# A wider band with fewer passes, thresholds moved on ScalarE, and a later place for the next logits in a top-p graph kernel

## The diff under test

The passes go from 7 to 4 in step 0 and from 10 to 8 in step 1 (4 of them on ScalarE, as before), and the fetch goes from 8 values out of two halves to 32 values out of eight parts; `floor`, the largest of the parts' eighth values, bounds what was surely seen. ScalarE moves its own threshold with short activations on one column, so `move_t` is gone from GpSimd. In step 1 the next logits are taken after `threshold`, ahead of `keep_by_count`, no longer between two passes.

```diff
-    PASSES = (7, 10)
+    PASSES = (4, 8)
     LEVELS = 4
-    TAKE = (5, 8)
+    TAKE = (3, 8)
+    WIN, PARTS = 32, 8
...
-        v8, cum8, w8 = cols[:, 32:40], cols[:, 40:48], cols[:, 48:56]
-        mx8 = cols[:, 56:56 + NCH]
-        v16 = cols[:, 64:80]
+        v_win, cum_win, w_win = cols[:, 32:32 + WIN], cols[:, 64:64 + WIN], cols[:, 96:96 + WIN]
+        best = cols[:, 64:64 + 8 * PARTS]
+        mx8 = cols[:, 128:128 + NCH]
+        floor = cols[:, 135:136]
...
-            def move_t(i, par):
-
-                for k in range(LEVELS):
-                    step_up = ratio(k + 1)
-                    pool.wait_ge(sums_made, (i - 1) * LEVELS + k + 1)
-                    nc.gpsimd.tensor_tensor(pool_mass, signs[par], t_of[par], ALU.mult)
-                    if k == 0:
-                        nc.gpsimd.tensor_tensor(pool_goal, S_part[par][0], S_part[par][1], ALU.add)
-                        pool.drain()
-                        nc.gpsimd.tensor_scalar(pool_goal, pool_goal, P_TOP, 0.0, ALU.mult, ALU.add)
-                    pool.drain()
-                    nc.gpsimd.tensor_scalar(pool_mass, pool_mass, 0.5, above_t[par], ALU.mult, ALU.add)
-                    pool.drain()
-                    nc.gpsimd.tensor_scalar(pool_mass, t_of[par], N / 2, pool_mass, ALU.mult, ALU.add)
-                    pool.drain()
-                    nc.gpsimd.tensor_scalar(pool_up, pool_mass, pool_goal, step_up - 1 / step_up, ALU.is_ge, ALU.mult)
-                    pool.drain()
-                    nc.gpsimd.tensor_scalar(t_of[par], pool_up, 1 / step_up, t_of[par], ALU.add, ALU.mult)
-                    pool.drain()
-                    nc.gpsimd.tensor_scalar(minus_t[par], t_of[par], -1.0, 0.0, ALU.mult, ALU.add).then_inc(t_moved, 1)
...
-            move_t(1, 1)
             pool.wait_ge(gb_in, 32)
             with pool.Fori(0, T // 2 - 1) as j:
-                move_t(j * 2 + 2, 0)
                 finish(j * 2)
-                move_t(j * 2 + 3, 1)
                 finish(j * 2 + 1)
...
             def level(i, par, k):
 
+                step_up = ratio(k + 1)
+                mean, spread = (step_up + 1 / step_up) / 2, (step_up - 1 / step_up) / 2
                 if k == 0:
                     act.wait_ge(exp_made, 2 * (T + i + 1))
-                else:
-                    act.wait_ge(t_moved, (i - 1) * LEVELS + k)
+                    nc.scalar.activation(act_goal, S_part[par][0], ACT.Identity, bias=S_part[par][1])
+                nc.scalar.activation(half_t, minus_t[par], ACT.Copy, scale=-0.5)
+                act.drain()
+                if k == 0:
+                    nc.scalar.activation(act_goal, act_goal, ACT.Copy, scale=-P_TOP)
+                    act.drain()
+                nc.scalar.activation(short, half_t, ACT.Identity, bias=act_goal, scale=float(N))
                 nc.scalar.activation(unread[:, :], E[par][:, 0:N], ACT.Relu, bias=minus_t[par], accum_out=above_t[par])
                 act.drain()
-                nc.scalar.activation(unread[:, :], E[par][:, 0:N], ACT.Sign, bias=minus_t[par],
-                                     accum_out=signs[par]).then_inc(sums_made, 1)
+                nc.scalar.activation(unread[:, :], E[par][:, 0:N], ACT.Sign, bias=minus_t[par], accum_out=signs[par])
+                act.drain()
+                nc.scalar.activation(short, signs[par], ACT.Identity, bias=short, scale=half_t)
+                act.drain()
+                nc.scalar.activation(factor, short, ACT.Sign, bias=above_t[par])
+                act.drain()
+                nc.scalar.activation(factor, factor, ACT.Copy, bias=mean, scale=spread)
+                act.drain()
+                nc.scalar.activation(minus_t[par], minus_t[par], ACT.Copy, scale=factor)
+                act.drain().then_inc(t_moved, 1)
...
-            def eight_below(par):
+            def window_below(par):
 
                 c, e = col, E[par]
                 for h, (a, b) in enumerate(((0, HALF), (HALF, N))):
                     nc.vector.scalar_tensor_tensor(out=masked[:, 0:b - a], in0=e[:, a:b], scalar=c["hi"], in1=e[:, a:b],
                                                    op0=ALU.is_le, op1=ALU.mult, accum_out=c["tmp"] if h == 0 else c["tmp2"])
                     dve.drain()
-                    nc.vector.max(v16[:, 8 * h:8 * h + 8], masked[:, 0:b - a])
+                    width = HALF * 2 // PARTS
+                    for k in range(PARTS // 2):
+                        m = h * (PARTS // 2) + k
+                        nc.vector.max(best[:, 8 * m:8 * m + 8], masked[:, k * width:min(b - a, (k + 1) * width)])
                     dve.drain()
-                nc.vector.max(v8, v16)
                 nc.vector.tensor_tensor(c["mass_hi"], c["tmp"], c["tmp2"], ALU.add)
-                dve.drain()
+                nc.vector.tensor_reduce(floor, best.rearrange("p (m k) -> p m k", k=8)[:, :, 7], AX.X, ALU.max)
+                for k in range(WIN // 8):
+                    v8 = v_win[:, 8 * k:8 * k + 8]
+                    nc.vector.max(v8, best)
+                    if k < WIN // 8 - 1:
+                        dve.drain()
+                        nc.vector.match_replace(best, v8, best, -1.0)
+                        dve.drain()
                 nc.vector.tensor_tensor(c["mass_hi"], S[par], c["mass_hi"], ALU.subtract)
...
+                nc.vector.tensor_scalar(c["v_star"], c["tmp"], v_win[:, WIN - 1:WIN], floor, ALU.max, ALU.max)
...
+                nc.vector.tensor_tensor(c["gap"], floor, c["v_star"], ALU.is_ge)
                 dve.drain()
 
                 nc.vector.tensor_tensor(c["up"], c["tmp"], c["tmp2"], ALU.add)
-                nc.vector.tensor_scalar(c["far"], c["tmp"], 2.0, None, ALU.is_lt)
-                dve.drain()
-                nc.vector.scalar_tensor_tensor(out=flags[:, 0:1], in0=c["up"], scalar=9.0, in1=c["far"],
+                nc.vector.tensor_scalar(c["far"], c["tmp"], 2.0, c["gap"], ALU.is_lt, ALU.max)
...
-                    nc.vector.tensor_scalar(c["t"], t_of[par], 1.0, None, ALU.mult)
+                    nc.vector.tensor_scalar(c["t"], minus_t[par], -1.0, None, ALU.mult)
...
-                eight_below(par)
+                window_below(par)
                 threshold(par)
                 if s == 1:
+                    between(PASSES[1])
                     keep_by_count(par)
```

More of the change, by code:

```diff
@@ L103, in build_top_p_gnn @@
         rstd = stdev[:, 0:T]
-        cols = sb("cols", [P, 80], f32)
+        cols = sb("cols", [P, 136], f32)
         flag_i = sb("flag_i", [P, 1], i32)
@@ L114, in build_top_p_gnn @@
         rinv = [cols[:, 28 + i:29 + i] for i in range(2)]
-        v8, cum8, w8 = cols[:, 32:40], cols[:, 40:48], cols[:, 48:56]
-        mx8 = cols[:, 56:56 + NCH]
-        v16 = cols[:, 64:80]
+        v_win, cum_win, w_win = cols[:, 32:32 + WIN], cols[:, 64:64 + WIN], cols[:, 96:96 + WIN]
+        best = cols[:, 64:64 + 8 * PARTS]
+        mx8 = cols[:, 128:128 + NCH]
+        floor = cols[:, 135:136]
         flags = sb("flags", [P, 32], f32)
         flagsT = stdev
-        st6, moments = w8[:, 0:6], cols[:, 30:32]
+        st6, moments = w_win[:, 0:6], cols[:, 30:32]
         more_cols = sb("more_cols", [P, 22], f32)
@@ L124, in build_top_p_gnn @@
         above_t, signs = [[more_cols[:, 4 + 2 * k + i:5 + 2 * k + i] for i in range(2)] for k in range(2)]
-        t_of, minus_t = [[more_cols[:, 8 + 2 * k + i:9 + 2 * k + i] for i in range(2)] for k in range(2)]
-        pool_goal, pool_mass, pool_up = [more_cols[:, 12 + k:13 + k] for k in range(3)]
+        minus_t = [more_cols[:, 8 + i:9 + i] for i in range(2)]
+        act_goal, half_t, short, factor = [more_cols[:, 10 + k:11 + k] for k in range(4)]
         adj_part = [more_cols[:, 15 + h:16 + h] for h in range(2)]
@@ L154, in build_top_p_gnn @@
         max_made, exp_made, mask_made = sem("max_made"), sem("exp_made"), sem("mask_made")
-        sums_made, t_moved = sem("sums_made"), sem("t_moved")
+        t_moved = sem("t_moved")
         turned, hi_made, hi_taken = sem("turned"), sem("hi_made"), sem("hi_taken")
@@ L735, in take_logits @@
                 if s == 1:
-                    nc.vector.memset(t_of[par], BOTTOM * ratio(0))
                     nc.vector.memset(minus_t[par], -BOTTOM * ratio(0))
@@ L785, in threshold @@
                 c = col
-                nc.vector.tensor_tensor_scan(cum8, v8, v8, c["mass_hi"], ALU.add, ALU.max)
+                nc.vector.tensor_tensor_scan(cum_win, v_win, v_win, c["mass_hi"], ALU.add, ALU.max)
                 dve.drain()
-                nc.vector.tensor_scalar(w8, cum8, c["goal"], None, ALU.is_ge)
+                nc.vector.tensor_scalar(w_win, cum_win, c["goal"], None, ALU.is_ge)
                 dve.drain()
-                nc.vector.tensor_tensor(cum8, w8, v8, ALU.mult)
+                nc.vector.tensor_tensor(cum_win, w_win, v_win, ALU.mult)
                 dve.drain()
-                nc.vector.tensor_reduce(c["tmp"], cum8, AX.X, ALU.max)
```

(20 more changed lines are left out.)

## The program it belongs to

```python
for s in range(2):
    logits = (Xa @ W1) @ W2 @ (Xa @ W3).T
    # per row: sort, softmax, keep values while the cumulated mass ahead of them is < 0.9
    A = softmax(where(kept, logits, -inf))
    Xf = R @ Xf            # R: adj + eye, rows divided by their sums
    Xa = A @ Xa
    Z = Z + Xf @ U1[s] + Xa @ U2[s]
out = x + layernorm(h + Z) * gamma + beta
```

## Where the time went without the edit

| what | value |
|---|---|
| median time, 3 runs | 4305.0 us |
| the profiled execution: span | 4301.1 us (the times of the executions: 4302.53 to 4305.1) |
| VectorE busy | 3139.2 us, 73% |
| TensorE busy | 3043.8 us, 71% |
| ScalarE busy | 1776.8 us, 41% |
| GpSimd busy | 1243.2 us, 29% |
| `light_pass` on VectorE (L744) | 342 times, 3714 ns each |
| flagged entries into `keep_by_count` (L901) | 27: the 26 tiles of step 1 and one of step 0, at 1782.5 us |
| mean granted TensorE clock | 0.852 |

### One profiled run, no edit

The page is one execution under the profiler, slowest core; times in us unless marked ns, Lnnn a source line. Parts: engine busy times, 40 slices in busy tenths (PEclk is TensorE's granted clock), DMA queues, the critical chain, the costliest instruction groups (busy, mean ns, idle before and its releaser), DMA issues.

```text
span 4301.1 us, 47315 instructions
## 1 busy us (share of the span) xinstructions
PE 3043.8 (71%) x13600; PEld 1523.8 (35%) x13650; DVE 3139.2 (73%) x4955; ACT 1776.8 (41%) x2456; POOL 1243.2 (29%) x1437
## 2 busy tenths in 40 slices
PE   4379999999999999654655767555657566755676
PEld 3244444444444444322222323222323232322332
DVE  4588788788878878528787767868677766787672
ACT  3344444444444544233443434343434443444431
POOL 3201000100000100012434544444533445334451
PEclk6689999999999999876877888777878878877788
DMA  4212112212221222140100001000000100001000
GB/s 156 66 42 84 66 69 73 77 64 73 77 73 61 76 75 69 53 157 1 41 24 24 24 33 40 24 24 24 27 30 24 40 24 28 29 27 37 24 25 33
DMA packets 101745, 217.20 MB, mean 50 GB/s; under 512 B 25524, under 2 KB 42164, under 8 KB 94897
## 3 DMA queue, kind: packets, MB, share of 16 engines
q1 hardware_dynamic: 101552, 215.44, 14.7%
HBM read 136.17 MB, written 79.23 MB: 50 GB/s over the span
## 4 chain that ended last, share of the span: by engine, by line
issue 37%; POOLq 21%; PE 19%; DVE 14%; POOL 4%; DMA 1%; another core or an unknown queue 1%; ACT 1%; SPq 1%; DVEq 1%; ACTq 0%
DVE masked L744 7%; POOLq L444 6%; POOLq L413 4%; POOLq L415 2%; PE pZ L1014 2%; PE pL L1049 2%; PE pT L1059 2%; PE pA L1076 2%; PE pA L1077 2%; PE pA L1078 2%; PE pR L1077 2%; PE pR L1078 2%; PE pR L1076 2%; POOL more_cols L436 2%; POOLq L446 2%
## 5 line engine op out<-in xcount | busy, mean ns | idle before, releaser
L744 DVE SCALAR_TENSOR_TENSOR masked<-E,cols 128x3327 bf16<-128x3327 f32 x342 | 1270.2, 3714 | 22.0 <-issue 0.5
L553 ACT ACTIVATE ring<-pT 128x512 f16<-128x512 f32 (+1 forms) x546 | 307.1, 566 | 1071.3 <-PE pT L1059 1071.3
L1059 PE MATMUL pT<-ident,E 128*128 128x128 f32 x1352 | 240.9, 313 | 659.7 <-DVE cols L942 600.3
L1076 PE MATMUL pA<-XA,ring 128*128 128x512 f16 x1352 | 532.6, 394 | 0.0
L1077 PE MATMUL pA<-XA,ring 128*128 128x512 f16 x1352 | 530.2, 392 | 0.0
L1078 PE MATMUL pA<-XA,ring 128*128 128x512 f16 x1352 | 527.1, 390 | 0.0
L1049 PE MATMUL pL<-K,qs 128*128 128x512 bf16 (+1 forms) x1042 | 301.0, 439 | 281.2 <-DMA qs<-q_dram 232.3
L408 POOL TENSOR_TENSOR more_cols<-more_cols 128x1 f32<-128x1 f32 x100 | 186.5, 1865 | 1066.8 <-ACT unread L542 1066.8
L730 DVE TENSOR_SCALAR_CACHE_REDUCE E<-pL 128x512 f32<-128x512 f32 (+1 forms) x364 | 230.5, 653 | 350.3 <-PE pL L1049 346.2
L540 ACT ACTIVATE unread<-E,more_cols 128x3327 uint8<-128x3327 f32 x100 | 307.1, 3071 | 364.5 <-POOL more_cols L422 363.7
L1059 PEld LDWEIGHTS pT<-ident,E 128*128 128x128 f32 x1352 | 189.2, 161 | 747.0 <-issue 528.9
(11 more groups left out here) (176 smaller groups left out, 5031.8 us busy)
## 6 DMA issues: line engine op xcount, KB each, us to landing
AD<-rt_dram SPq DMA_DIRECT2D x26, 1664.0 KB, 6.9
AD<-in_adj_dram SPq DMA_DIRECT2D x25, 1663.5 KB
rt_dram<-ring SPq DMA_DIRECT2D x156, 256.0 KB, 2.0
zt<-h_plus_z SPq DMA_DIRECT2D x52, 256.0 KB, 2.7
h_plus_z<-XN SPq DMA_DIRECT2D x26, 256.0 KB, 2.1
xa_next<-xah SPq DMA_DIRECT2D x26, 256.0 KB, 2.0
h_plus_z<-zt SPq DMA_DIRECT2D x26, 256.0 KB, 2.1
XA<-xa_next SPq DMA_DIRECT2D x2, 3328.0 KB, 20.6
```

Source lines behind the costliest of these rows:

```text
L553: nc.scalar.activation(ring[slot][:, 0:m, 0:P], pT[bank][:, 0:m, :], ACT.Copy).then_inc(hi_made, 1)
L744: nc.vector.scalar_tensor_tensor(out=choice[:, 0:N], in0=E[par][:, 0:N], scalar=c["t"], in1=E[par][:, 0:N], op0=ALU.is_gt, op1=ALU.mult, a ...
L1059: last = nc.tensor.matmul(pT[bank][:, b % GB, :], src[:, b * P:(b + 1) * P], ident[:, :], is_transpose=True, start=(b % GB == 0), stop=Fal ...
L1076: nc.tensor.matmul(acc[:, :], whi, xhi, start=(b == 0), stop=False)
```

## Forecast, written ahead of the run

The prediction took step 1 as bound by its ring through ScalarE's levels and VectorE's share, and step 0 by TensorE. It summed 4305 - 205 - 150 - 10 + 20 = 3960 us, range 3870 to 4070.

## On the chip

Change in run time: -7.0%.

| | before | after |
|---|---|---|
| median time | 4303.76 us (4 runs, 4297.77 to 4305.1) | 3996.66 us (4 runs, 3995.35 to 4008.7) |
| ratio, 95% interval | | 0.9299 [0.9284, 0.9313] |
| span of the profiled execution | 4301.1 us | 4006.9 us |
| TensorE, VectorE busy | 3043.8, 3139.2 us | 3014.4, 2670.6 us |
| ScalarE, GpSimd busy | 1776.8, 1243.2 us | 1946.2, 551.6 us |

The account below looks back on a forecast made before the run.

Parts of the forecast that it names:

- 345 us of gain: Whole kernel: from 4305 us, 205, 150 and 10 us taken off and 20 us added back, giving 3960 us.
- 38 us up to the threshold and 38 us behind it, a ring of 76 us: Step 1: logits to threshold 38 us, 10 less; threshold to logits taken 17.2 + 13.5 + 7 us; ring 11 us less.
- the 205 I had: Step 1, plain tiles: a ring 11 us shorter on some 19 tiles gains 205 us.
- Two passes of 4.3 us go: Step 1, VectorE's share of the ring: two passes of 4.3 us fall away, while the fetch grows by about 4 us.
- The wait for the logits is filled by the fetch: Step 1, VectorE: the 8.4 us wait for TensorE's logits is filled by the fetch, now ahead of them.
- The term of 150 us: Step 1: of six second fetches, some 24 us each, one or two stay; these tiles gain 17 to 34 us each.
- The 10 us that I added: Start of step 1: it gains another 10 us.
- I took 20 us off the gain: Step 0, bound by TensorE: VectorE's 10 us less per tile gives little; several tiles may be flagged, costing 20 us.
- The fear of flagged tiles: Step 0: most tiles flagged and fetching twice, some 27 us extra on 20 tiles, ending near 4480 us; slower 0.05.

## Afterwards

### Why the prediction was right, and where its reasons failed

I had forecast 3960 us, from 3870 to 4070; it became 3996.66. The direction, the stage and the two parts of the new ring were right: 255 of the 294 us by which the profiled executions differ come from step 1. Wrong were the reading of what held the old ring, the price of a second fetch and what limits step 0; the errors of size partly cancelled: the sum had 345 us of gain, and 307 came.

**The main cause.** A ring of step 1 goes from one taking of logits to the next: ScalarE's exponentials and four levels until VectorE has its threshold, then the time until the next logits are taken. In the kernel before, each ring went twice through GpSimd: through four threshold moves between ScalarE's levels, and then, in program order behind them, through the last work on an earlier tile (normalising and adding), which held back the store, the load of the next queries and so the next logits. The ring was 48.6 us up to the threshold plus 38.2 us behind it. The change takes the moves off GpSimd, and with them both holds: 40.0 us up to the threshold, GpSimd's work off the ring, and 39.1 us behind the threshold, which are now VectorE's own four passes, fetch and taking. A plain ring, one without a second fetch, fell from 87.1 to 78.9 us, 189 us on 23 rings. Shown from two sides: with only that load of the queries moved ahead, the old kernel took 4081.9 us, 5% less, and its plain ring 76.2 us; with only the moves on ScalarE it took 4115.0 us, and the plain ring 76.9 us. The moves are not the only way out: with them left on GpSimd and the rest of the change made, the kernel took 4060.6 us and the plain ring 81.3 us, since GpSimd's late work and the load then hide behind VectorE's passes and fetch.

**"38 us up to the threshold and 38 us behind it, a ring of 76 us."** It was 78.9, 40.0 and 39.1, so both terms held but for their size. A level takes 8.4 us where I had assumed 8, and ScalarE puts some 2 us of other work between two levels; VectorE's four passes take 18.9 us where I had 17.2. The plain rings gained 189 us, near the 205 I had, and in the part where I had put it.

**"Two passes of 4.3 us go."** This is the reason that failed. I explained the 38.2 us of the old ring by VectorE's passes and a wait of 8.4 us for TensorE. The passes were hidden: ahead of the logits VectorE stood idle 8 to 10 us, TensorE waited 10.1 us for the load of the queries, and the load for GpSimd. That the new part came out as long as the old one, though other work sets it, was luck. What the wider band with its fewer passes is worth hangs on the rest: with the moves on ScalarE and the logits taken ahead of the fetch, the kernel took 4115.0 us with the old bands and ten passes (plain ring 76.9 us), and 3825.6 us with the wide ones and eight (70.9 us).

**"The wait for the logits is filled by the fetch."** It is filled, and the ring pays for it. The sum had the fetch in the ring, so its number held; that the place costs I had not seen. Once GpSimd is out of the way, the first logits are ready some 6 us before the fetch is done; TensorE stands still meanwhile and its granted clock falls to 0.63 in the taking. With the logits taken ahead of the fetch the kernel took 3825.6 us, 171 us less than the change, with 70.9 us per plain ring against 78.9. The new place was the part of the change that cost.

**Second fetches.** Their number was right: six became one in step 1. Their price was mis-sized. I gave 24 us to each; on the old ring they cost 13.7 us (100.8 less 87.1). With only the load moved ahead one cost 18 us, with only the moves on ScalarE 24, so on the old ring a part lay hidden behind GpSimd's work. The term of 150 us measures 66: six times 13.7, less the 15.9 us of the one that is left.

**The start of step 1.** The 10 us that I added were not there: from the first taking to the third it is 116.4 us before and 116.9 us after. The end, from the last taking on, gave 11.6 us that I had not counted.

**Step 0.** I took 20 us off the gain; it gave 27.5 us. I had it bound by TensorE, which was busy over 90%, but VectorE set every second tile, by a 5.5 us gap at the head of its loop on top of seven passes: 65.5 and 59.4 us alternated, and now every tile but a flagged one takes 59.4. With the seven passes put back into the changed kernel it took 4054.8 us, 58 us more. The fear of flagged tiles was overdone, not empty: one tile more is flagged than before, with a second fetch, and costs 43 us (102.6 against 59.4).

What stays open: what TensorE's 59.4 us per tile of step 0 are made of, why VectorE stands at the head of its loop, and how much the wider band gives in the kernel before, with nothing else changed.

### What to carry to other kernels

When an engine waits for a second one, ask what that one waited for, down to the load and the queue that issued it: here a wait for a matmul was a wait for GpSimd, behind which a load stood in program order. A small job handed to an engine that also has long ones can pay twice, once for the hand-over and once for all that queues behind it. And a wait is not filled for nothing: work put ahead of the operation that the next stage needs lengthens the ring as soon as the wait it was meant to fill is gone: here by 8.0 us. Nor do gains add that shorten one chain: 184 us and 238 us alone were 307 us together.

### What was not expected of the hardware

- A GpSimd instruction on one column that takes 0.19 us took 4.39 us beside a scan on VectorE, and another 3.57 us beside a pass of VectorE; each ended with VectorE's instruction, within 0.05 us.
- After 6.9 us without a matmul TensorE had a granted clock of 0.63 in the next 7 us, between its levels of 1.2 and 2.4 GHz, where it was 1.00 in the kernel whose logits followed on its products at once.
- VectorE stood 5.54 us at the head of its loop over pairs of tiles in step 0, with nothing that the profile shows to wait for.
